# Fewer identity products on TensorE at entry and exit of a head attention

## The edit

Nine rows of identity products hold fewer of them, and one is gone; nothing else differs.

```diff
             a.weigh(3)
-            a.keep_busy(5)
+            a.keep_busy(3)
             a.turn_o(3)
-            a.keep_busy(5)
+            a.keep_busy(4)
             a.turn_attn(1)
-            a.keep_busy(4)
+            a.keep_busy(2)
             a.out_product(1)
-            b.keep_busy_t(16)
+            b.keep_busy_t(8)
             b.project_q(0)
             b.project_kv(0)
             L.tensor(pe, 1)
-            b.keep_busy_t(8)
+            b.keep_busy_t(5)
             b.project_q(1)
             b.project_kv(1)
             b.turn_q(0)
             b.turn_k(0)
-            b.keep_busy_s(9)
+            b.keep_busy_s(5)
             b.scores(0)
-            b.keep_busy_s(5)
+            b.keep_busy_s(2)
             b.project_q(2)
-            b.keep_busy_s(4)
+            b.keep_busy_s(2)
             b.project_kv(2)
             b.keep_busy_s(5)
             b.turn_q(1)
@@
             out_product(UNITS - 1, range(1))
-            keep_busy(bank_kv[0], 5)
             out_product(UNITS - 1, range(1, 2))
@@
             keep_busy(pe, 6)
             turn_x(pe, b)
-            keep_busy(pe, 5)
+            keep_busy(pe, 4)
             logits(pe, b)
```

## The program it belongs to

```python
def _L0_xattn_ref(hidden_states, cond, ...):
    ln_out = _ln(hidden_states, ln_w, ln_b)
    q = _ln(_fp8_linear_pertensor(ln_out, wq, wq_scale, q_in_scale).reshape(b, s, g, hpg, d), qln_w, qln_b)
    k = _ln(_fp8_linear_pertensor(ln_out, wk, wk_scale, k_in_scale).reshape(b, s, g, d), kln_w, kln_b)
    v = _fp8_linear_pertensor(ln_out, wv, wv_scale, v_in_scale).reshape(b, s, g, d)
    core = _gqa(q, k, v).reshape(b, s, nh * d)
    ...
    xout = _gqa(qx, kx, vx).reshape(b, s, nh * d)
    catq = _div_clamp_fp8(jnp.concatenate([core, xout], axis=-1), proj_smooth)
    return jnp.einsum('bsi,oi->bso', catq, wproj) * (proj_in_scale * proj_w_scale)

x = _layernorm(x + _L0_attn_ref(x, ...), axis=-1)
x = _layernorm(x + _L0_xattn_ref(x, ctx_2048, ...), axis=-1)
x = _layernorm(x + _L0_ffn_ref(x, ...), axis=-1)
```

## Where the time went without the edit

| what | value |
|---|---|
| time, median of 3 runs | 262.77 us (262.49 to 263.22) |
| the profiled execution's own time | 263.07 us |
| its span, slowest core (core 1) | 261.2 us |
| spans of the 8 cores | 259.3 to 261.2 us |
| TensorE busy | 237.2 us (91% of the span) |
| VectorE busy | 184.7 us (71%) |
| ScalarE busy | 177.5 us (68%) |
| GpSimd busy | 165.2 us (63%) |
| mean granted TensorE clock, core 1 | 0.986 |

### Profiler output for the unedited kernel

The page is one execution under the profiler, slowest core; times in us unless marked ns, Lnnn a source line. Parts: engine busy times, 40 slices in busy tenths (PEclk is TensorE's granted clock), DMA queues, the critical chain, the costliest instruction groups (busy, mean ns, idle before and its releaser), DMA issues.

```text
span 261.2 us, 5152 instructions; the slowest of 8 cores (259.3 to 261.2 us)
## 1 busy us (share of the span) xinstructions
PE 237.2 (91%) x1680; PEld 206.9 (79%) x1680; DVE 184.7 (71%) x554; ACT 177.5 (68%) x480; POOL 165.2 (63%) x207
## 2 busy tenths in 40 slices
PE   2879999999899999999996798999999989999991
PEld 0446559799678888798974588999999989999991
DVE  0589558976658898989887784787777765555554
ACT  1149755498999999999999335566775666666620
POOL 4089113675587868855572416969887768888802
PEclk9999999999999999999999899999999999999996
DMA  4744910869715254240013001656676457540001
GB/s 112 179 127 136 205 67 3 247 161 244 241 29 214 74 179 156 87 82 4 0 13 68 3 0 60 178 169 191 191 182 184 130 150 197 177 136 4 0 3 40
DMA packets 11324, 30.16 MB, mean 115 GB/s; under 512 B 2593, under 2 KB 4514, under 8 KB 10658
## 3 DMA queue, kind: packets, MB, share of 16 engines
q1 hardware_dynamic: 9280, 19.53, 26.3%
q0 software_dynamic: 1440, 10.03, 14.2%
q10 hardware_dynamic: 578, 0.27, 0.5%
HBM read 31.66 MB, written 0.26 MB: 122 GB/s over the span
## 4 chain that ended last, share of the span: by engine, by line
PE 46%; ACT 24%; DVE 13%; POOL 7%; issue 4%; POOLq 0%; DVEq 0%; ACTq 0%
ACT sb_b_probs L1054 7%; PE bank L1704 6%; PE bank L1706 6%; PE bank L1705 6%; ACT sb_normed L1023 5%; PE bank L1299 4%; PE bank L1728 3%; PE bank L1730 3%; PE bank L1729 3%; ACT sb_normed L1031 3%; ACT sb_qTb L1041 2%; POOL sb_e_wl L1441 2%; ACT sb_b_pT L1061 2%; ACT sb_kTb L1047 2%; DVE sb_b_st L1102 2%
## 5 line engine op out<-in xcount | busy, mean ns | idle before, releaser
L1441 POOL TENSOR_TENSOR sb_e_wl<-sb_e_raw,sb_e_wh 128x768 fp32r<-128x768 f32 x40 | 74.2, 1863 | 18.2 <-ACT sb_e_wh L1461 15.1
L1704 PE MATMUL bank<-sb_x_h,sb_e_wh 128*128 128x256 f32 x160 | 45.0, 281 | 0.3 <-POOL sb_e_wl L1441 0.3
L1706 PE MATMUL bank<-sb_x_l,sb_e_wh 128*128 128x256 f32 x160 | 44.6, 279 | 0.0
L1705 PE MATMUL bank<-sb_x_h,sb_e_wl 128*128 128x256 f32 x160 | 44.6, 279 | 0.0
L1501 ACT ACTIVATE sb_e_hid_h<-bank 128x256 fp32r<-128x256 f32 x40 | 15.5, 386 | 31.1 <-DVE bank L1630 23.3
L1461 ACT ACTIVATE sb_e_wh<-sb_e_raw 128x768 fp32r<-128x768 f32 x40 | 33.4, 845 | 0.0
L1704 PEld LDWEIGHTS bank<-sb_x_h,sb_e_wh 128*128 128x128 f32 x160 | 30.1, 188 | 0.5 <-issue 0.5
L1705 PEld LDWEIGHTS bank<-sb_x_h,sb_e_wl 128*128 128x128 f32 x160 | 30.0, 188 | 0.0
L1706 PEld LDWEIGHTS bank<-sb_x_l,sb_e_wh 128*128 128x128 f32 x160 | 30.0, 188 | 0.0
L979 POOL TENSOR_TENSOR sb_b_probs<-sb_b_probs,sb_b_precip 128x256 f32<-128x256 f32 x32 | 21.4, 687 | 12.3 <-DVE sb_b_precip L1134 11.6
L1023 ACT ACTIVATE sb_normed<-bank,sb_b_nbias,sb_b_nrstd 128x128 f32<-128x128 f32 x64 | 25.4, 541 | 1.7 <-POOL sb_b_nbias L972 1.7
(11 more groups left out here) (205 smaller groups left out, 641.2 us busy)
## 6 DMA issues: line engine op xcount, KB each, us to landing
sb_e_raw<-w_tiles SPq DMA_DIRECT2D x40, 384.0 KB, 3.6
sb_w<-w_pairs POOLq DMA_DIRECT2D x4, 1536.0 KB, 9.3
sb_wc_raw<-wc_pairs SPq DMA_DIRECT2D x4, 512.0 KB, 6.5
sb_wp<-wproj_pairs POOLq DMA_DIRECT2D x4, 512.0 KB, 9.0
sb_sel<-sel POOLq DMA_DIRECT2D x1, 1536.0 KB, 8.0
sb_xT<-xT SPq DMA_DIRECT2D x1, 256.0 KB, 4.1
sb_w_o<-w_oT SPq DMA_DIRECT2D x1, 256.0 KB, 3.3
sb_xres<-x SPq DMA_DIRECT2D x1, 256.0 KB, 7.2
```

The source lines that it names most:

```text
L1441: pool.tensor_tensor(w_l[k][:], e.raw[t % RAWS][:], w_h[k][:].bitcast(F32), ALU.subtract).then_inc(w_ready, 1)
L1704: pe.matmul(bank[:, 0:NT], w_h[k][:, col], e.x_h[:, c, :], start=(c == 0), stop=False)
L1705: pe.matmul(bank[:, 0:NT], w_l[k][:, col], e.x_h[:, c, :], start=False, stop=False)
L1706: mm = pe.matmul(bank[:, 0:NT], w_h[k][:, col], e.x_l[:, c, :], start=False, stop=(c == KC - 1))
```

## On the chip

New time over old: 0.9853, so faster.

| | before | after |
|---|---|---|
| time, median of 4 runs each | 262.63 us (262.28 to 263.22) | 258.93 us (258.41 to 259.03) |
| ratio, 95% interval | | 0.9853 (0.983 to 0.9876) |
| spans of the 8 cores, profiled execution | 259.3 to 261.2 us | 255.7 to 257.2 us |
| TensorE busy | 237.2 us (91%) | 232.3 us (90%) |
| mean granted clock, per core | 0.986 to 0.997 | 0.987 to 0.993 |

The kernel became 3.7 us faster (262.63 - 258.93). The page of the profile after, parts 1 and 2: busy us with the share of the span, then 40 slices of 6.4 us.

The account below looks back on a forecast made before the run. TensorE's written order was taken to bound the kernel where the change acts. Entry 2.6 us plus exit 1.05 us made about 3.6 us, less some 0.4 us: 259.6 us, range 258.5 to 262.0 us.

Parts of the forecast that it names:

- only the part of a row that outlasts the other wait counts: All changed rows: 31 identity products cost 7.2 us, but only what ends after the other wait is gained.
- the first projection comes 1.5 us earlier, and the norms behind it by 1.2 to 1.5 us: Head attention's entry: with eight products for sixteen, rounding rests release the first projection 1.5 us earlier; norms, turns, roots follow.
- the row of nine before the first scores gives 0.7 us, and the short rows after it 0.4 us: Entry: nine products outlast the kept keys, about 0.7 us; short rows up to the next scores, an estimated 0.4 us.
- ScalarE's loop carries the entry's shift to the exit: After the entry: ScalarE's saturated loop begins some 2.6 us earlier and carries that shift to the exit.
- the exit gives 1.05 us and the expert stage keeps it: Exit: the last output product's second half, held behind five products, gains 1.05 us; TensorE's expert stage carries it on.
- 0.4 us is to be taken off for the clock and other waits: Whole kernel: some 0.4 us off the summed gain, for waits elsewhere and the clock, seen at 0.91 on core 1.
- the way to a slower kernel is the clock: Entry and exit: clock falls to 1.2 GHz, some 8 us of work doubles, about 267 us; chance of slower 0.07.

## Looking back

### Why the prediction was right, and where its sizes were off

The main cause: the gain of 3.7 us is waiting on TensorE behind products that nobody reads. TensorE issues in the written order, and identity products stood in front of work whose operands were ready. With the eight entry rows shortened alone the kernel took 259.74 us against 262.77 us. With only the row between the halves of the last output product taken out it took 261.99 against 262.74 us. In mean span over all cores the two give 3.2 and 0.9 us, the whole change 4.1 us.

**That only the part of a row that outlasts the other wait counts.** Right. The change removes 31 products, 7.2 us at 0.233 us each, and the time fell by 3.7 us. When all 36 products left at the entry were removed as well, 17 of them ahead of the first projection, it did not start sooner (6.45 to 6.46 us after the self-attention's last weighing, on the cores whose clock was full up to there, with and without), since VectorE's rounding rests release it.

**That the first projection comes 1.5 us earlier, and the norms behind it by 1.2 to 1.5 us.** The mechanism was right, the term 0.2 us too small: it came 1.72 us earlier, and so did the turn of the keys. Halving the row of sixteen alone gave 1.34 us, so what the forecast counted was worth 0.2 us less than it said. The step that was missed is that VectorE's own work moved: it waits for TensorE's turn of the attention output, and the shorter row ahead of that turn moved the rests forward by the other 0.38 us. The three rows ahead of the self-attention's last output product shortened alone, with the sixteen left in, moved everything by 0.69 us and took the kernel to 261.83 us. The prediction gave them no term.

**That the row of nine before the first scores gives 0.7 us, and the short rows after it 0.4 us.** They gave 0.89 us (2.61 - 1.72) and 0.79 us (3.40 - 2.61). The last term was the one most mis-sized: it was an estimate for rows of five and four that lost five products together, 1.17 us of TensorE's time, and two thirds of it counted.

**That ScalarE's loop carries the entry's shift to the exit.** Right: with the entry rows alone shortened the mean span fell by 3.2 us, of 3.40 us in the entry, and from the turn of the second queries to the last scores every core took 82.2 to 82.6 us before and after, with ScalarE busy for 96 to 97% of it.

**That the exit gives 1.05 us and the expert stage keeps it.** Right: 0.95 us, and 98.4 us from the last router product to the end before and after. The row ahead of the last router product, which lost one product, gave nothing: the exit takes 5.62 us with five products there and with four.

**That 0.4 us is to be taken off for the clock and other waits.** The sum of the starts is 3.40 + 0.95 = 4.35 us, the mean span fell by 4.1 us and the time by 3.7 us. Part of this is a fall of the clock to 1.2 GHz at the end of the head attention: in the profiled executions it met three of eight cores before and four after, at 1.4 us for each core it meets. Windows of the kernel before show it on core 1 and not on core 2:

```profile
144.00:150.00 6.00, 4.20 (x22) 0.83 0.01 3
```

```profile
144.00:150.00 6.00, 4.09 (x28) 1.00 0.00 0
```

One core in eight more makes 0.2 us of mean span, about what is missing of 4.35 us. That the time fell by 3.7 us and not by 4.1 us is no finding: the interval of the ratio is 3.3 to 4.5 us, and against the 262.7 to 262.8 us of the kernel before beside the experiments the gain is 3.8 us. So the forecast gain of 3.2 us (3.6 - 0.4) stands against 3.7 us: 0.8 us too little at the entry, 0.1 us too much at the exit, and a deduction 0.25 us too small (0.4 against 4.35 - 3.7), which is less than the noise of the time.

**That the way to a slower kernel is the clock.** The mechanism is real but did not act on this change: between 30 and 141 us the granted clock stayed at 1.00 on all cores. It acted once no identity product was left at the entry: TensorE of core 4 then stood idle for 0.72, 0.74, 0.47 and 2.29 us between its pieces of work, the clock fell to half on every core (on four of them before the longest of these gaps began), and the kernel took 260.49 us. The price, 1.6 us over the changed kernel, is below the 7 us that the prediction named (267 against 259.6 us). The two do not compare in full, since the prediction meant a slow clock at the entry and at the exit, and only the entry was emptied. At the entry the half clock lasted 6.8 to 10.2 us; that it cost no more fits the chain of waits of the changed kernel there, which runs over VectorE, but how much each engine holds was not isolated. By the Trainium skill, "TensorE: Matmul & The Clock Gate", Part 1, the array's clock knows two states, 1.2 and 2.4 GHz, and "the default state is throttled, and activity releases the throttle"; the traces agree: between 42 and 50 us the mean granted clock of core 4 was 1.00 with the rows and 0.53 without them.

The busy share was no guide to any of this: TensorE is 91% busy before and 90% after. The Trainium skill, "Trainium Kernel Development and Optimization", Performance Expectations, calls matmul busy time "a bad metric for how close a kernel is to roofline", for the reason that matmuls are pipelined. This case agrees, for a second reason: 7.2 us of that busy time produced nothing.

### What to carry to other kernels

A row of filler products should end just before the operand behind it is ready: compare its end with the end of the instruction that releases the next work, take off what outlasts it, and read the trace again, since shortening one row also moves the engines that wait for TensorE. Do not take the rest away for being free: here the 36 products left at the entry held the clock and were worth 1.6 us. Where a slow clock meets some cores and not others, compare starts within a core, and leave the time of the slowest core for the end.

### What the runs showed of the hardware that was not expected

All cores of a kernel run the same instructions, yet a clock fall at the end of the head attention meets only some: in the profiled executions between one of eight cores (with the three rows ahead of the self-attention's last output product shortened) and seven of eight (with the row of sixteen halved). It costs each 1.4 us (9.67 against 8.26 us from the last scores to the end of the last weighing). What decides which cores it meets was not isolated.

The time of a kernel is not always its slowest span and a constant: seven kernels lay 1.8 to 1.9 us above it, one 2.4 to 2.9 us. That one lacks six identity products of the kernel before, five between the halves of the last output product and one ahead of the last router product. With the one product back the excess was 1.8 us, and in the changed kernel, which lacks the same six and 25 at the entry, it is 1.8 us too. What causes it is open.
